# A vision-transformer tower on one core: new orders in attention and patterns, a five-part convolution, recall and its norm in one loop

### Which function is being tuned?

```python
# attention (per image): q, k = exp(clip(ln(x) @ w + b)); v = x @ vw + vb
kv = cumsum(einsum('blah,bldh->bladh', k, v)); qkv = einsum('blah,bladh->bldh', q, kv)
y = x[..., None] + ln(qkv / den); out = relu(relu(y @ w1 + b1) @ w2 + b2) + x
# memory layer: x = layernorm(h)
xc = causal depthwise convolution of x, 4 taps, + bias
q = l2norm(xc @ q_w.T)
eta, alpha = means over batch and features of sigmoid(mlp(xc))        # the "gates", one per position
o_t = q_t + gelu(q_t @ w1_t) @ w2_t, with w1_t, w2_t scaled by alpha and shifted by 0.01 eta per position
h = h + o
# pattern layer: x = layernorm(h)
input_acts = gelu(x @ input_patterns.T)                # 512 wide; top 64 kept, the rest zero
process_acts = gelu(input_repr @ process_input_weights.T)  # 256 wide; top 128 chosen
p_weights = softmax(top 128);  agg = sum(p_weights * process_values[top 128])
output_acts = gelu(agg @ output_input_weights.T)       # 512 wide; top 64 chosen
h = h + sum(top_o_acts * output_patterns[top 64])
```

### What was edited?

In attention TensorE's order changes at two waits. The convolution gets a loop with five staggered parts and two buffers of a copy of its centred input; recall and renorm become one loop. In patterns the selection of the 128 of 256 works on "spread" (the activations plus a tiny ramp made by GpSimd): eight interleaved combs of 32 columns, then five rounds on the 64 candidates give a ladder of 40 rungs, of which the one wanted is the threshold. TensorE's transposes of kept_out and ACT's copies of them move to the front of a window, ACT's last sum of signs for the output stage moves to the next window, and DVE's windows are no longer a hardware loop. In the new bodies below, + marks lines that are new and lines without a mark are kept; the bodies that they replace stand in the listing above.

```diff
# attention, TensorE's cycle
                     if e:
+                        pe.wait_ge(s["z_out"], 8 * c + 8)
+                        mlp1(1, range(0, 2))
                         pe.wait_ge(s["zsum"], c + 1)
                         mm(bank[4][:, 0:PAIR], core.meanh, zs1[:, :], start=True, stop=True).then_inc(s["mean"], 1)
-                        mlp1(1)
+                        mlp1(1, range(2, HEADS))
...
                         mlp1(3, range(4, HEADS)).then_inc(s["m"], 1)
-                        pe.wait_ge(s["xs_lo"], c + 1)
-                        for f in range(4):
-                            mlp1_end(f)
                     if b:
                         pe.wait_ge(s["mask"], 6 * m + 6)
                     if a:
                     if head:
                         mm(bank[5][:, 0:PAIR], core.center, pair(hT, h3), start=True, stop=True).then_inc(s["ch"], 1)
                     if b:
-                        for i in range(6):
+                        head_inputs(1 - par, 0)
+                    if e:
+                        pe.wait_ge(s["xs_lo"], c + 1)
+                        for f in range(4):
+                            mlp1_end(f)
+                    if b:
+                        for i in range(1, 6):
                             if e and i >= 3:
                                 pe.wait_ge(s["hid"], 4 * c + i - 2)
                             head_inputs(1 - par, i)
...
# the new loop helpers
+def lagged(eng, last, lead, step):
+    for j in range(lead):
+        step(j, j % 2)
+    n = (NQUAD - lead) // 2
+    with eng.Fori(0, n) as t:
+        step(t * 2 + lead, lead % 2)
+        step(t * 2 + lead + 1, 1 - lead % 2)
+    for j in range(lead + 2 * n, last + 1):
+        step(j, j % 2)
+def there(i):
+    return not isinstance(i, int) or 0 <= i < NQUAD
...
# convolve: the new step of TensorE, of ACT and of DVE (LEAD = 6, LAST = NQUAD + 4)
+                    b, c, d = j - 1, j - 3, j - 4
+                    if there(b):
+                        pe.wait_ge(s["sq"], b + 1)
+                        at_least(pe, s["bounded"], d)
+                        project(core, SUMS, core.mean, half_of(square[1 - par])).then_inc(s["ssq"], 1)
+                    if there(j):
+                        at_least(pe, s["xc"], j)
+                        project(core, CH, core.center, half_of(hT, j)).then_inc(s["ch"], 1)
+                    if there(d):
+                        pe.wait_ge(s["qsq"], d + 1)
+                        if there(b):
+                            pe.wait_ge(s["lnv"], b + 1)
+                        else:
+                            pe.wait_ge(s["bounded"], d)
+                        project(core, SUMS, core.mean, half_of(qsq)).then_inc(s["qss"], 1)
+                    if there(c):
+                        pe.wait_ge(s["x"], c + 1)
+                        at_least(pe, s["qn"], c - 1)
+                        project(core, Q[1 - par], res["w"][:, 0:P], half_of(res["x"], c)).then_inc(s["q"], 1)
+                lagged(pe, LAST, LEAD, step)
...
+                    b, d, e = j - 1, j - 4, j - 5
+                    if there(d):
+                        act.wait_ge(s["q"], d + 1)
+                        at_least(act, s["qss"], d)
+                        f(heads(qsq[:, :], 2), halves(Q[par]), ACT.Square).then_inc(s["qsq"], 1)
+                    if there(b):
+                        act.wait_ge(s["ssq"], b + 1)
+                        at_least(act, s["rstd"], b)
+                        f(heads(lnv[:, :], 2), halves(SUMS), ACT.Ln, bias=core.eps).then_inc(s["lnv"], 1)
+                    if there(e):
+                        act.wait_ge(s["bounded"], e + 1)
+                        at_least(act, s["rnorm"], e)
+                        f(lnq[:, :], qss[:, :], ACT.Ln, scale=float(D * 2 ** 20)).then_inc(s["lnq"], 1)
+                        act.wait_ge(s["lnq"], e + 1)
+                        at_least(act, s["qn"], e)
+                        f(rnorm[:, :], lnq[:, :], ACT.Exp, scale=-0.5, bias=core.ln1024).then_inc(s["rnorm"], 1)
+                    if there(b):
+                        act.wait_ge(s["lnv"], b + 1)
+                        at_least(act, s["xn"], b - 1)
+                        f(rstd[1 - par][:, :], lnv[:, :], ACT.Exp, scale=-0.5).then_inc(s["rstd"], 1)
+                    if there(j):
                         act.wait_ge(s["ch"], j + 1)
+                        at_least(act, s["ssq"], j - 1)
+                        f(heads(square[par][:, :], 2), halves(CH), ACT.Square).then_inc(s["sq"], 1)
+                        at_least(act, s["xn"], j - 1)
+                        nc.scalar.copy(heads(centred[par][:, :], 2), halves(CH)).then_inc(s["xc"], 1)
+                lagged(act, LAST, LEAD, step)
...
+                    b, d, e = j - 2, j - 4, j - 5
+                    if there(b):
+                        out = heads(quad(res["x"], b), 4)
+                        def tap(t):
+                            if t == 0:
+                                dve.wait_ge(s["xn"], b + 1)
+                                return v.tensor_scalar(out, shifted(0), taps[:, 0:1], taps[:, TAPS:TAPS + 1],
+                                                       ALU.mult, ALU.add)
+                            dve.wait_ge(s["tap"], 3 * b + t)
+                            return v.scalar_tensor_tensor(out=out, in0=shifted(t), scalar=taps[:, t:t + 1], in1=out,
                                                           op0=ALU.mult, op1=ALU.add)
+                        dve.wait_ge(s["rstd"], b + 1)
+                        at_least(dve, s["x"], b)
+                        tt(heads(padded[:, :], 4)[:, :, PAD:], heads(centred[par][:, :], 4), heads(rstd[par][:, :], 4), ALU.mult
+                           ).then_inc(s["xn"], 1)
+                        tap(0).then_inc(s["tap"], 1)
+                        tap(1).then_inc(s["tap"], 1)
+                    if there(e):
+                        dve.wait_ge(s["rnorm"], e + 1)
+                        tt(heads(quad(res["q"], e), 2), halves(Q[1 - par]), heads(rnorm[:, :], 2), ALU.mult
+                           ).then_inc(s["qn"], 1)
+                    if there(b):
+                        tap(2).then_inc(s["tap"], 1)
+                        tap(3).then_inc(s["x"], 1)
+                    if there(d):
+                        dve.wait_ge(s["qss"], d + 1)
+                        at_least(dve, s["lnq"], d)
+                        v.tensor_scalar(heads(qss[:, :], 2), halves(SUMS), 1e-24 / D, None, ALU.max
                                         ).then_inc(s["bounded"], 1)
+                lagged(dve, LAST, LEAD, step)
...
# recall: the new step of TensorE, of ACT and of DVE (LEAD = 4, LAST = NQUAD + 3)
+                    b, c, d = j - 1, j - 2, j - 3
+                    if there(j):
                         pe.wait_ge(s["q"], j + 1)
                         at_least(pe, s["gelu"], j)
+                        at_least(pe, s["lnv"], j - 3)
+                        shifted(FIRST, w(0), qd, qs).then_inc(s["hid"], 1)
+                    if there(b):
+                        pe.wait_ge(s["g"], b + 1)
+                        at_least(pe, s["o"], b)
+                        shifted(OUT, w(1), gd, gs).then_inc(s["out"], 1)
+                    if there(c):
+                        pe.wait_ge(s["stored"], c + 1)
+                        at_least(pe, s["xn"], c - 1)
+                        project(core, CH[par], core.center, half_of(hT, c)).then_inc(s["ch"], 1)
+                    if there(d):
+                        pe.wait_ge(s["sq"], d + 1)
+                        if there(j):
+                            pe.wait_ge(s["gelu"], j + 1)
+                        else:
+                            pe.wait_ge(s["lnv"], d)
+                        project(core, FIRST, core.mean, half_of(square[1 - par])).then_inc(s["ssq"], 1)
+                lagged(pe, LAST, LEAD, step)
...
+                    c, d = j - 2, j - 3
+                    if there(j):
+                        nc.scalar.preload_act_table_set("gelu_and_others")
                         act.wait_ge(s["hid"], j + 1)
                         at_least(act, s["g"], j - 1)
+                        f(heads(g[par][:, :], 2), halves(FIRST), ACT.Gelu).then_inc(s["gelu"], 1)
+                    if there(c):
+                        act.wait_ge(s["ch"], c + 1)
+                        at_least(act, s["ssq"], c - 1)
+                        f(heads(square[par][:, :], 2), halves(CH[par]), ACT.Square).then_inc(s["sq"], 1)
+                    if there(d):
+                        nc.scalar.preload_act_table_set("natural_log_exp_and_others")
+                        act.wait_ge(s["ssq"], d + 1)
+                        at_least(act, s["rstd"], d)
+                        f(heads(lnv[:, :], 2), halves(FIRST), ACT.Ln, bias=core.eps).then_inc(s["lnv"], 1)
+                        act.wait_ge(s["lnv"], d + 1)
+                        at_least(act, s["xn"], d)
```

(165 more changed lines are left out.)

251 lines of the change are left out of this document (49 added, 202 removed).

### Where does the old version spend its time?

One profiled execution on the slowest core, in us unless ns is written; L12 is line 12 of the kernel. 1 busy time (PEld: TensorE's weight loads), 2 busy tenths in 40 slices (PEclk: granted clock), 3 DMA queues, 4 the chain that ended last, 5 costly groups with the idle time before them and its releaser, 6 DMA issues. The chain is left out here.

```text
span 3452.7 us, 53842 instructions
## 1 busy us (share of the span) xinstructions
PE 2819.4 (82%) x15668; PEld 2375.0 (69%) x15668; DVE 2290.2 (66%) x7351; ACT 1831.4 (53%) x3923; POOL 649.5 (19%) x912
## 2 busy tenths in 40 slices
PE   8799999999999997999999996688555746676737
PEld 6478888888888886999999994365333535554535
DVE  4366666666666645666666665546178979999987
ACT  1255555555555544444444444442368757878745
POOL 0033343433333330000000000050011111211110
PEclk9899999999999998999999998898577868888868
DMA  8332323222222310000000000000000000000000
GB/s 312 102 80 59 75 57 74 62 69 68 63 74 58 76 32 38 1 0 0 0 0 0 0 0 6 0 0 0 14 1 3 6 5 5 8 5 7 5 5 12
DMA packets 99375, 119.53 MB, mean 35 GB/s; under 512 B 18409, under 2 KB 93425, under 8 KB 98866
## 3 DMA queue, kind: packets, MB, share of 16 engines
q1 hardware_dynamic: 98818, 117.36, 12.3%
q10 hardware_dynamic: 432, 0.85, 0.1%
HBM read 37.93 MB, written 4.72 MB: 12 GB/s over the span
## 5 line engine op out<-in xcount | busy, mean ns | idle before, releaser
L1005 ACT ACTIVATE moe_gel<-banks,moe_up_b 128x384 f32<-128x384 f32 x384 | 220.5, 581 | 365.7 <-PE banks L924 365.4
L1061 DVE SCALAR_TENSOR_TENSOR moe_hid<-banks,moe_up_b,moe_gel 128x384 f32<-128x384 f32 x384 | 235.0, 617 | 211.0 <-ACT moe_gel L1005 211.0
L547 PE MATMUL banks<-att_u_hi,att_m_lo 128*128 128x288 f32 x1024 | 320.9, 313 | 0.0
L548 PE MATMUL banks<-att_u_hi,att_m_hi 128*128 128x288 f32 x1024 | 303.0, 296 | 0.0
L549 PE MATMUL banks<-att_u_lo,att_m_hi 128*128 128x288 f32 x1024 | 302.6, 295 | 0.0
L932 PE MATMUL banks<-moe_w_down,moe_hid 128*128 128x128 f32 x2304 | 290.2, 276 | 1.2
L932 PEld LDWEIGHTS banks<-moe_w_down,moe_hid 128*128 128x128 f32 x2304 | 282.4, 191 | 5.7 <-issue 5.0
L922 PE MATMUL banks<-moe_x_hi,moe_w_lo 128*128 128x384 f32 x768 | 280.8, 366 | 4.3 <-POOL moe_x_lo L905 2.8
L924 PE MATMUL banks<-moe_x_hi,moe_w_hi 128*128 128x384 f32 x768 | 258.5, 337 | 0.0
L923 PE MATMUL banks<-moe_x_lo,moe_w_hi 128*128 128x384 f32 x768 | 258.2, 336 | 0.0
L496 POOL TENSOR_TENSOR att_zs<-att_z 128x576 f32<-128x576 f32 x128 | 201.3, 1593 | 199.0 <-ACT att_z L705 130.5
(11 more groups left out here) (346 smaller groups left out, 7531.1 us busy)
## 6 DMA issues: line engine op xcount, KB each, us to landing
x<-in_x SPq DMA_DIRECT2D x32, 858.0 KB, 4.6
att_kk<-att_k_hi SPq DMA_DIRECT2D x256, 72.0 KB, 2.1
att_kk<-att_k_lo SPq DMA_DIRECT2D x256, 72.0 KB, 2.1
att_qq<-att_q_hi SPq DMA_DIRECT2D x256, 72.0 KB, 2.1
att_qq<-att_q_lo SPq DMA_DIRECT2D x256, 72.0 KB, 2.1
out_tokens<-pat_final SPq DMA_DIRECT2D x24, 192.0 KB, 2.1
fold_w<-in_att_w SPq DMA_DIRECT2D x1, 2048.0 KB, 17.1
moe_w_up<-in_moe_up SPq DMA_DIRECT2D x1, 2048.0 KB
```

Of the source, the lines that this page charges most:

```text
L547: mm(out, w["m_lo"][:, m], u_hi[:, of_head(h)], start=h == 0, stop=False)
L548: mm(out, w["m_hi"][:, m], u_hi[:, of_head(h)], start=False, stop=False)
L1005: f(gel[c][:, :], bank[2 * c][:, 0:CHUNK], ACT.Gelu_apprx_sigmoid, bias=up_b[:, 4 * e + c:4 * e + c + 1]).then_inc(s["gelu"], 1)
L1061: v.scalar_tensor_tensor(out=hid[e % 2][:, c * CHUNK:(c + 1) * CHUNK], in0=bank[2 * c + 1][:, 0:CHUNK], scalar=up_b1[:, m:m + 1], in1=gel[ ...
```

### How fast was the old version?

| | before |
| --- | --- |
| median of 3 runs | 3451.04 us (3449.67 to 3453.29) |
| the profiled execution | 3454.85 us, span 3452.7 us |
| busy PE, PEld, DVE | 2819.4 us (82%), 2375.0 us (69%), 2290.2 us (66%) |
| busy ACT, POOL | 1831.4 us (53%), 649.5 us (19%) |
| first and last start of DVE's write of conv_padded, of ACT's renorm_square | 2104.4 to 2223.1, 2390.7 to 2484.0 us |
| in patterns: DVE idle ahead of its first step of a window, by "issue" | 24.1 us in 7 gaps, 3.7 the longest |
| in patterns: DVE idle ahead of kept_out, for TensorE's transposes | 24.2 us in 6 gaps, 12.2 the longest |

### What happened to the run time?

Faster: a run takes 5.0% less time than it did.

The kernel after takes 3278.77 us (3277.83 to 3280.23), the kernel before beside it 3450.83 us (3449.67 to 3453.29): ratio 0.9501, 95% interval 0.9484 to 0.9517. That is 172 us less; 226 were forecast, and the time lies inside the range.

The account below looks back on a forecast made before the run. Each stage had its own limit: TensorE in attention, DVE in convolution and patterns, TensorE with most work in recall and renorm. 3451 - 28 - 38 - 46 - 115 = 3224 us; predicted 3225 us, range 3150 to 3305.

Parts of the forecast that it names:

- The step that failed most: Patterns: DVE binds, and its lighter work brings a window from 35 to 31 us, -115 us for the stage.
- the new selection: Patterns: eight-way searches of 32 columns and five rounds on 64 save DVE about 2.5 us a window.
- Two full reselections: Patterns: two full reselections should mostly vanish; one was priced at some 16 us.
- the loop's jumps on DVE: Patterns: the hardware loop's jump on DVE goes, 24 us in all.
- Attention: TensorE binds; ready matmuls ahead of its two waits gain about half of 54 us, -28 us.
- Convolution: Staggered over five parts, DVE's 5.2 us a quad should bind: 144 to about 105 us, -38 us.
- Recall with its norm: One loop, TensorE with most work: 16 quads at 7.8 us plus 10, 135 against 181 us, -46 us.
- The strongest way to the other side: Patterns: wide combs send 18 of 72 chunks through full reselection, costing 290 us, about 3510 us; chance of slower 0.03.

### Why was the prediction right in direction and too large in size?

**What made the kernel 172 us faster.** Four stages, each seen by the first instructions of the two traces: attention 47 us, convolution 25, recall with its norm 36, patterns 66.5. The largest single causes were put back alone. With attention's matmuls that wait for DVE's low half of xs (att_xs_lo) moved back in front of the next pair's first input products, the kernel took 3320.1 us instead of 3278.8. With the old selection on DVE it took 3315.0 us, and two windows in which 256-column searches are run again in full came back at 66 and 64 us, against about 35 without them. The move in attention (42 us) and the two reselections that no longer run (62 us) are together 104 of the 172 us. No run puts back a part of the convolution or of recall; what is said of their limits below is read from waits and not tested.

**The step that failed most: that a window of patterns would go from 35 to 31 us because DVE binds it and DVE's work gets lighter.** The forecast for the stage was -115 us, and -66.5 were measured. DVE's work did get lighter: the new selection took 11.0 us in a window, the old 12.8, which is 1.8 less where 2.5 were forecast. But the steady window stayed where it was, 35.3 us before, with DVE busy 94% of it, and 35.4 after, with 89%. The limit moved to a ring between ACT and TensorE: 15.4 us on TensorE from the transposed weights (probT) through the aggregation, twelve products, to the third product of the process stage, and 19.7 us on ACT from there to the next probT. TensorE's part was long for two reasons, and each was removed alone:
- The new order puts the last products for an older chunk (finish, 3.4 us) ahead of the product that ACT waits for, so that ACT stood still for 4.5 us in each window. With finish moved behind the product that sums the flags the windows took 33.1 us and the kernel 3238.7.
- With its transposes early, TensorE stood still for 12.5 us ahead of the aggregation and then ran it in 2.82 us at granted clock 0.50, the lower of its two levels (1.2 and 2.4 GHz). With eleven unread products in that gap the granted clock was 1.00, the aggregation took 1.52 us, the window 33.5 us, and the kernel 3260.7.

The Trainium skill, page "TensorE: Matmul & The Clock Gate", section "Why this matters for your kernels", advises to leave no idle gaps between bursts of matmuls, since the engine falls back to its lower clock. The filled gap agrees, with 1.76 us a window.

**Lighter work on DVE even made the windows longer.** With the new orders and the old selection the 14 windows between the two reselections took 33.3 us each, and DVE was busy 99% of that time; with the new selection they took 35.4. The slower DVE released TensorE's transposes later, TensorE stood still for 1.4 us instead of 12.5, and the aggregation took 1.52 us. So in the profiled runs the new selection brings 62 us for the two reselections and costs 29 in the 14 windows between them; by the medians the kernel is 36 us faster with it.

**The same step, second layer.** Even without the ring 31 us was not reached. With finish moved DVE was busy 635.8 of 640 us, at 32.9 us of work in a window of 33.1. Its work had grown by 1.5 us, since GpSimd's new addition for spread, 1.82 us, stretched DVE steps that ran beside it, one of 16 columns from 0.23 to 1.86 us. The forecast priced that addition at nothing. The Trainium skill, page "SBUF — State Buffer", section "Who interferes with whom", says that a DVE instruction with two SBUF inputs contends with a GpSimd instruction that reads SBUF, and that the pair of ports that the two share is locked for one of them at a time. The step and the addition, side by side for the same 1.8 us, agree.

**Where patterns did gain.** Two full reselections vanished, as forecast: 30.6 and 30.9 us, nearly all of the 66.5. The prediction had priced a reselection at some 16 us, half of that. A 46.2 us window with a wait of 12.2 us of DVE for TensorE's transposes shrank by 13 us. With the old order of TensorE and ACT it came back, but the steady windows became 0.5 us shorter, the tail 5 us, and the kernel took 3276.7 us, so the new order is worth nothing in sum. The forecast of 24 us for the loop's jumps on DVE was wrong: with the loop back the kernel took 3279.0 us, because the jumps only replace waits of an engine that is not the limit.

**Attention: the mechanism was right, the term too small.** It credited half of 54 us of TensorE's waits, 28; 47 came. The two waits were not alike. The one for att_xs_lo, 35.7 us, gave its whole length and more: 42 us. The one for GpSimd's sums (zsum), 18.7 us, was for the most part replaced: the wait for the scores grew from 4.9 to 19.0 us, and about 5 were gained.

**Convolution: the limit was misplaced.** DVE's 5.2 us a quad should have bound; a quad took 6.7 us, with waits on all three engines: DVE waits 24.0 us for ACT's reciprocal norm and ACT 36 us for TensorE's products. The stage gave -25 us instead of -38. **Recall with its norm: the size per quad was right** (7.65 us from first to last norm write, 7.8 forecast); fill and edges took 142 - 16 x 7.65 = 20 us instead of 10, and before the stage took 178 and not 181: -36 instead of -46.

**The strongest way to the other side**, more chunks in the full reselection than before, did not come: the kernel after ran none.

**Luck in the total.** Patterns, convolution and recall gave 49 + 13 + 10 us less than forecast and attention 19 more, so misses of opposite sign met. Inside patterns it was the same: the steady windows gave nothing, and the two reselections gave 62 us instead of the 32 that 16 us each would have been. At that price the kernel would have come out near 3308 us, above the 3305 us at which the range ends.

**Open.** The tail of patterns is 6 us longer than before. With the old order of TensorE and ACT put back 5 of them went; which part of the order costs them was not separated. Moving finish and filling the gap were not tried together; with DVE at 32.9 us of work little more than the first would be my expectation. That no reselection runs holds for these inputs.

### What carries over to other kernels?

When the busiest engine of a loop gets lighter, follow the ring of the others before crediting the gain: here DVE was busy 94% of the steady windows, and they did not shrink at all when its work did. Ask of every step that is placed early in an engine's order who waits for what now stands behind it, and how long the engine will then be idle before its next work on the ring. Credit removed waits of the limiting engine by what follows them: one of the two in attention brought its whole length, three quarters of the other went to the next wait.

### What did the runs show of the hardware that I had not expected?

- Idle time made later work slower: the same twelve products of 128 columns took 2.82 us at granted clock 0.50 after a standstill of 12.5 us, and 1.52 us at 1.00 behind unread products or, with the old selection, after a standstill of 1.4 us. The length of that one gap does not settle it: with the old order of TensorE and ACT they took 2.82 us in most windows, behind gaps of about 3 us. 187 us more of busy TensorE in 640 us made the kernel 18 us faster.
- A DVE step of 16 columns, 0.23 us by itself, took 1.86 us beside one GpSimd addition of 1.82 us: the price of this addition depends on whether it falls into DVE's waits.
- Leaving out DVE's jump back, 18.0 us in seven passes of its loop, gained nothing.
